# First attention and first mixture in one program per engine, with weights centred in PSUM

**Profile.** One profiled execution on the slowest core, in us unless ns is written; L12 is line 12 of the kernel. 1 busy time (PEld: TensorE's weight loads), 2 busy tenths in 40 slices (PEclk: granted clock), 3 DMA queues, 4 the chain that ended last, 5 costly groups with the idle time before them and its releaser, 6 DMA issues. The chain is left out here.

```text
span 1830.4 us, 37160 instructions
## 1 busy us (share of the span) xinstructions
PE 1507.4 (82%) x14066; PEld 786.8 (43%) x14138; DVE 1341.5 (73%) x2672; ACT 820.7 (45%) x1278; POOL 449.4 (25%) x469
## 2 busy tenths in 40 slices
PE   5769999999999579999999755887787856799993
PEld 3522222222222136666676644222222223577993
DVE  6736778776887678888888566999999956554432
ACT  2466666666666244444444263000001057656541
POOL 2340000000000015555555620000000122243565
PEclk9989999999999889999999966999999977899996
DMA  8543433343343470000000056322222000455795
GB/s 287 230 163 86 120 101 109 104 122 106 105 111 86 133 277 1 2 2 2 2 2 2 4 196 231 109 84 84 94 84 83 13 13 11 137 182 169 248 300 161
DMA packets 130164, 199.35 MB, mean 109 GB/s; under 512 B 35824, under 2 KB 83760, under 8 KB 128464
## 3 DMA queue, kind: packets, MB, share of 16 engines
q1 hardware_dynamic: 106928, 179.02, 29.8%
q10 hardware_dynamic: 18976, 9.70, 1.8%
q0 software_dynamic: 4096, 8.40, 1.6%
HBM read 109.50 MB, written 57.41 MB: 91 GB/s over the span
## 5 line engine op out<-in xcount | busy, mean ns | idle before, releaser
L655 ACT ACTIVATE arena<-ps 128x1024 f32<-128x1024 f32 x256 | 248.3, 1022 | 187.7 <-PE ps L582 187.7
L1236 DVE SCALAR_TENSOR_TENSOR arena<-arena,masks 128x1024 f32<-128x1024 f32 x256 | 320.4, 1321 | 6.2 <-PEq L1189 5.3
L1206 PE MATMUL ps<-arena 128*32 128x512 f32 x2048 | 244.7, 623 | 70.9 <-DVE arena L1236 70.9
L674 DVE TENSOR_SCALAR arena<-arena 128x1024 f32<-128x1024 f32 x256 | 170.4, 676 | 93.2 <-ACT arena L655 92.2
L1497 ACT ACTIVATE arena<-ps 128x512 f16<-128x512 f32 x256 | 152.2, 595 | 172.1 <-PE ps L1427 170.4
L1463 PEld LDWEIGHTS ps<-arena 128*128 128x128 f16 x3072 | 191.1, 98 | 60.0 <-DVE arena L1602 5.0
L1427 PE MATMUL ps<-arena 128*128 128x512 f16 x768 | 208.4, 382 | 6.4 <-DVE arena L1602 6.2
L1602 DVE SCALAR_TENSOR_TENSOR arena<-ps,arena 128x512 f16<-128x512 f32 x256 | 172.5, 685 | 55.4 <-ACT arena L1497 54.6
L1463 PE MATMUL ps<-arena 128*128 128x128 f16 x3072 | 210.9, 219 | 1.4 <-DVE arena L1602 0.7
L1715 POOL TENSOR_TENSOR arena<-arena 128x512 f32<-128x512 f32 (+2 forms) x192 | 157.2, 819 | 158.4 <-DVE arena L1661 147.7
L1206 PEld LDWEIGHTS ps<-arena 128*32 128x32 f32 x2048 | 62.5, 114 | 246.9 <-issue 127.2
(11 more groups left out here) (229 smaller groups left out, 2164.9 us busy)
## 6 DMA issues: line engine op xcount, KB each, us to landing
arena<-rec_rows SPq DMA_DIRECT2D x256, 128.0 KB, 2.7
arena<-arena SPq DMA_DIRECT2D x92, 320.0 KB
arena<-gat_rows SPq DMA_DIRECT2D x8, 2048.0 KB, 7.7
qk_parts<-arena SPq DMA_DIRECT2D x8, 1024.0 KB, 4.4
arena<-qk_parts SPq DMA_DIRECT2D x32, 256.0 KB, 2.8
gat_values<-arena SPq DMA_DIRECT2D x16, 512.0 KB, 2.7
arena<-gat_values SPq DMA_DIRECT2D x16, 512.0 KB, 8.5
sorted_x<-arena SPq DMA_DIRECT2D x12, 512.0 KB
```

The costliest lines, as they stand in the source:

```text
L655: nc.scalar.activation(weights(c, n), k.bank2(BANKS[2 * (n % 2)]), ACT.Exp, scale=SCALE).then_inc(exp_done, 1)
L674: nc.vector.tensor_scalar(p, p, E_LO, E_HI, ALU.max, ALU.min).then_inc(clip_done, 1)
L1206: last = nc.tensor.matmul(k.ps[h * HS:(h + 1) * HS, 4 * u + bank + half, :], w[:, u, c * P + h * HS:c * P + (h + 1) * HS], halves(pm[:, 4 ...
L1236: nc.vector.scalar_tensor_tensor(out=pm[:, 4 * (c % 2) + h, :], in0=rows[:, u, h, :], scalar=small[:, u, c * H + h:c * H + h + 1], in1=edg ...
```

**Starting point.**

| what | value |
|---|---|
| median of 3 runs | 1829.26 us (1828.68 to 1829.94) |
| the profiled execution | 1832.44 us |
| its span | 1830.4 us |
| TensorE (PE) busy | 1507.4 us, 82% |
| VectorE (DVE) busy | 1341.5 us, 73% |
| ScalarE (ACT) busy | 820.7 us, 45% |
| GpSimd (POOL) busy | 449.4 us, 25% |

**Computes.**

```python
def _L0_gnn_ref(x, adj_matrix, Wq, bq, Wk, bk, Wv, bv, Wo, bo, gamma, beta):
    ...
    scores = jnp.einsum('bhnd,bhjcd->bhnjc', q, kc) / jnp.sqrt(jnp.asarray(Dh, dtype=q.dtype))
    scores = jnp.clip(scores, -10.0, 10.0)
    scores = jnp.where(mask == 0, jnp.asarray(-10.0, scores.dtype), scores)
    attn = jax.nn.softmax(scores, axis=-1)
    ctx = jnp.einsum('bhnjc,bhjcd->bhnd', attn, vc)
    ...
    out = ctx @ Wo.T + bo
    out = out + x
    mu = jnp.mean(out, axis=-1, keepdims=True)
    var = jnp.mean(jnp.square(out - mu), axis=-1, keepdims=True)
    out = (out - mu) * jax.lax.rsqrt(var + EPS) * gamma + beta
    return out

def _L0_ffn_ref(x, Wg, bg, bias, W1, b1, W2, b2):
    ...
    gate_logits = x_flat @ Wg + bg + bias
    topk_vals, topk_idx = jax.lax.top_k(gate_logits, TOP_K)
    topk_w = jax.nn.softmax(topk_vals, axis=-1)
    combine = (jax.nn.one_hot(topk_idx, NUM_EXPERTS, dtype=x.dtype) * topk_w[..., None]).sum(axis=1)
    h = jax.nn.relu(jnp.einsum('td,edh->teh', x_flat, W1) + b1)
    y = jnp.einsum('teh,ehd->ted', h, W2) + b2
    out = jnp.einsum('ted,te->td', y, combine)
    return out.reshape(x.shape)

x = x + _L0_gnn_ref(_layernorm(x, axis=-1), adj, ...)
x = x + _L0_ffn_ref(_layernorm(x, axis=-1), ...)
```

**Modification.** The attention no longer has a block of its own. Its engine programs run at the head of the mixture's, which is given the last pieces of the attention (the last denominators, values, divisions, projection and norm) as functions in the dictionary `before`, and calls them between its own steps. The mixture's weights are fetched during the first batch. Its first statistics, the first two normalisations and the split of w2 are called in the last batch (`beside`). The centred weights are made by a product with `ident - 1/D` and a rank-one product with the bias row, both fp32 in PSUM, from where the high and low parts are taken. The tiles of the mixture share memory with the attention's, and its PSUM banks are others. The diff, cut to its core and without changes of indentation:

```diff
-def attention0(k, scr, buffers, experts_next):
+def attention0(k, scr, buffers):
...
                     round_trip(back(b, u, c, DEN_LAG), back(b, u, c, RECIP_LAG))
+                if is_first(b):
+                    beside(c)
...
+    return {
+        "sync": sync, "gpsimd": gpsimd, "tensor": tensor, "vector": vector, "scalar": scalar,
+        "weights_free": lambda eng: eng.wait_ge(exp_done, 4 * C * B + 2),
...
+        "denominators": lambda pe: denominators(pe, *g7), "project": lambda pe: project(pe, B - 1, g7[1], C * B + 1),
+        "values": lambda pe, c: values(pe, *(g6, g7)[c - (C - 2)]), "copy_den": lambda act: copy_den(act, *g7),
...
-            def sum_columns():
+            def centre_weights(part):
+                first, count, bank = WEIGHT_PARTS[part]
+                if part == 0:
+                    pe.wait_ge(ex.loaded, 16 * len(ex.loads))
                 pe.wait_ge(consts_made, E + 1)
-                for i in range(4):
-                    last = nc.tensor.matmul(k.ps[:, i, :], ones, ex.w1[:, i * 512:(i + 1) * 512], start=True, stop=True)
-                last = nc.tensor.matmul(k.ps[:, 4, 0:E], ones, ex.wg, start=True, stop=True)
+                    pe.wait_ge(w_step, 1)
+                    before["weights_free"](pe)
+                if part == 2:
+                    pe.wait_ge(w_step, 3)
+                for i in range(count):
+                    columns = slice((first + i) * 512, (first + i + 1) * 512)
+                    nc.tensor.matmul(k.ps[:, bank + i, :], centred, ex.w1[:, columns], start=True, stop=False)
+                    last = nc.tensor.matmul(k.ps[:, bank + i, :], inv_d[0:1, :], ex.b1[0:1, columns], start=False, stop=True)
                 last.then_inc(cols_summed, 1)
...
-            pe.wait_ge(ex.loaded, 16 * len(ex.loads))
-            sum_columns()
+            before["tensor"](pe, None)
+            centre_weights(0)
+            before["denominators"](pe)
+            turn(0)
+            centre_weights(1)
+            before["values"](pe, C - 2)
+            centre_weights(2)
+            centre_gate()
             for n in span:
...
+                    if n < 0 and s == 1:
+                        before["values"](pe, C - 1)
+                        turn(1)
+                    if n < 0 and s == 5:
+                        before["project"](pe)
...
+            before["scalar"](act, beside)
+            w1_high(0)
+            before["copy_den"](act)
+            x_high(0)
+            w1_high(1)
+            w1_high(2)
+            gate_high()
+            before["values_of"](act, C - 3)
...
-            def fold_biases():
...
+            def w1_low(part):
+                first, count, bank = WEIGHT_PARTS[part]
+                columns = slice(first * 512, (first + count) * 512)
+                dve.wait_ge(w_high, part + 2)
+                stt(out=w1[:, 1, columns], in0=k.ps[:, bank:bank + count, :].rearrange("p a n -> p (a n)"), scalar=WS1,
+                    in1=w1[:, 0, columns], op0=ALU.mult, op1=ALU.subtract).then_inc(w_step, 1)
...
+            def beside(c):
+                if c == 0:
+                    centre_matrix()
+                    statistics(0, 0)
+                    statistics(0, 1)
+                if c == 1:
+                    variance(0)
+                if c == 2:
+                    offsets(0)
+                    w2_low()
+
+            before["vector"](dve, beside)
+            before["reciprocal"](dve, C - 2)
+            w1_low(0)
+            before["divide"](dve, C - 3)
+            before["accumulate"](dve, C - 3)
+            x_low(0)
+            w1_low(1)
+            before["reciprocal"](dve, C - 1)
+            before["divide"](dve, C - 2)
+            before["accumulate"](dve, C - 2)
+            w1_low(2)
+            gate_low()
...
+                    if n < 0:
+                        if s == 1:
+                            x_low(1)
+                        if s == 2:
+                            before["divide"](dve, C - 1)
+                            before["accumulate"](dve, C - 1)
+                        if s == 7:
+                            before["add"](dve)
+                        if s in (8, 9):
+                            before["statistics"](dve, s - 8)
+                        if s == 10:
+                            before["variance"](dve)
+                        if s in (11, 12):
+                            before["centre"](dve, s - 11)
+                        if s in (13, 14):
+                            before["residual"](dve, s - 13)
...
-        attention0(k, scr, first, first_experts)
-        experts0(k, scr, first_experts)
+        experts0(k, scr, first_experts, attention0(k, scr, first))
```

More of the change, by code:

```diff
@@ L5 @@
+from collections import namedtuple
 from contextlib import ExitStack
@@ L435, in is_first, with is_last @@
     return isinstance(b, int) and b == 0
+def is_last(b):
+    return isinstance(b, int) and b == B - 1
 class Attention0Buffers:
@@ new lines, in sync, with store_den, load_den, store_rec @@
+    def sync(sp, beside):
+        sp.sem_inc(den_stored, 16)
+        sp.sem_inc(rec_stored, 16)
+        def store_den(b, u, c):
+            g = C * b + c
+            sp.wait_ge(den_copied, g + 2)
+            sp.dma_start(scr.den[c % 2], den[0:P:HS, :]).then_inc(den_stored, 16)
+        def load_den(b, u, c):
+            g = C * b + c
+            sp.wait_ge(den_stored, 16 * g + 32)
+            sp.dma_start(r_in[:], scr.den[c % 2].rearrange("h (a t) -> (h a) t", t=HS)).then_inc(den_loaded, 16)
+        def store_rec(b, u, c):
+            g = C * b + c
+            sp.wait_ge(recip_done, g + 1)
+            sp.dma_start(scr.rec[c % 2].rearrange("h (a t) -> (h a) t", t=HS), r_out[:]).then_inc(rec_stored, 16)
+        def load_rec(b, u, c):
+            g = C * b + c
+            sp.wait_ge(rec_stored, 16 * g + 32)
+            sp.wait_ge(ratio_done, g + 1)
+            for h in range(H):
+                sp.dma_start(r_rows[h * HS:(h + 1) * HS, c % 2, :],
+                             scr.rec[c % 2, h:h + 1, :].to_broadcast([HS, N])).then_inc(rec_loaded, 16)
+        def round_trip(newer, older):
+            if older:
+                store_rec(*older)
+            if newer:
+                store_den(*newer)
+            if older:
+                load_rec(*older)
+            if newer:
+                load_den(*newer)
+        def body(b, u, _):
+            for c in range(C):
+                if 2 <= c < 2 + LOADS and not isinstance(b, int):
+                    if c == 2:
+                        sp.wait_ge(pv_done, C * b + SLOTS)
+                    buffers.load(sp, b + 1, 1 - u, c - 2)
+                if c == 1 and not is_first(b):
+                    sp.wait_ge(y_added, b)
+                    sp.dma_start(xb[:, :], scr.xb[bass.ds(b - 1, 1)].rearrange("o p t -> (o p) t")).then_inc(xb_loaded, 16)
+                round_trip(back(b, u, c, DEN_LAG), back(b, u, c, RECIP_LAG))
+                if is_first(b):
+                    beside(c)
+        def last():
+            g6, g7 = tail(2)
+            round_trip(g7, g6)
+            round_trip(None, g7)
+            sp.wait_ge(y_added, B)
+            sp.dma_start(xb[:, :], scr.xb[B - 1]).then_inc(xb_loaded, 16)
+        Peeled.run(sp, body, last)
@@ new lines, in denominators @@
+    def denominators(pe, b, u, c):
+        g = C * b + c
+        pe.wait_ge(den_copied, g + 1)
+        if c == PROJECT_AT and not is_first(b):
+            pe.wait_ge(y_added, b + 1)
+        pe.wait_ge(clip_done, 4 * g + 4)
+        for half in range(2):
+            for h in range(H):
+                last = nc.tensor.matmul(k.ps[h * HS:(h + 1) * HS, DEN_BANK + half, :], k.ones[:],
+                                        pm[:, c % SLOTS, half, h, :], start=True, stop=True)
+        last.then_inc(den_done, 1)
@@ new lines, in values, with project @@
+    def values(pe, b, u, c):
+        g = C * b + c
+        pe.wait_ge(ratio_done, g + 2)
+        for half in range(2):
+            for h in range(H):
+                last = nc.tensor.matmul(k.ps[h * HS:(h + 1) * HS, CTX_BANK + half, :],
+                                        buffers.v[u][:, c * P + h * HS:c * P + (h + 1) * HS],
+                                        pm[:, c % SLOTS, half, h, :], start=True, stop=True)
+        last.then_inc(pv_done, 1)
+    def project(pe, b, u, copies):
+        pe.wait_ge(summed, (C - 1) * b + C - 1)
+        pe.wait_ge(den_copied, copies)
+        for i in range(C):
+            last = nc.tensor.matmul(k.bank2(DEN_BANK)[:, i * P:(i + 1) * P], ctx_sum[:, u, i * P:(i + 1) * P],
+                                    k.w0[:, 3, :], start=True, stop=True)
+        last.then_inc(o_done, 1)
@@ new lines, in tensor, with scores, body @@
+    def tensor(pe, beside):
+        pe.sem_inc(o_done, 2)
+        pe.sem_inc(pv_done, SLOTS)
+        def scores(b, u, half_b, c, half):
+            at = 4 * (C * b + c) + 2 * half
+            for h in range(H):
```

(218 more changed lines are left out.)

408 lines of the change are left out of this document (86 added, 322 removed).

**After the run.** The edit saved 0.84% of the run time.

The kernel after the change takes 1814.97 us (median of 4 runs, 1808.88 to 1819.40), the kernel before 1829.11 us (4 runs beside it, 1828.68 to 1829.94). The ratio is 0.9916, with a 95% interval of 0.9893 to 0.9939: 14.1 us faster. The profiled execution took 1819.40 us, with a span of 1817.6 us against 1830.4 us.

What follows compares the result with a forecast made beforehand. The seam was taken as bound by latency, not by any engine, with VectorE the limit after the change. Outputs starting at 657 to 659 instead of 676.8 gave about 18 us, hence 1811 us, between 1804 and 1820.

Steps and rivals of the forecast that it cites:

- The main cause: Seam of first attention and first mixture: latency-bound; with overlap, outputs start at about 657 to 659, not 676.8 us.
- the length of the hidden unit: Mixture's first hidden unit, from about 628 us: VectorE's 14.4, 8.6 and 2.4 us plus 3.6 idle make 29 us.
- The fp32 centring's total: Weight centring on TensorE: grows from 5.60 us to some 7 to 9 us by the rank-one bias products.
- The 2 us of delay: First attention's last batch: ends about 2 us later, as VectorE and ScalarE each take some 5 us more.
- The strongest way to a slower kernel: Last eight chunks: queued mixture work delays round trips, 3 us more each, no overlap gained, about 1835 us; slower 0.03.
- all that lies behind the seam: After the first output products: the mixture is unchanged and TensorE sets its pace; no loss was counted there.

Runs made afterwards that it cites:

- the later 14: Unchanged kernel before, 14 runs in a later session on one chip beside the follow-up experiments: 1827.6 to 1846.1 us, median 1835.8.

**Why the prediction was right, and which terms were off.**

**The main cause held.** The prediction said that the seam of the two layers was a chain of latencies and that running the attention's tail beside the mixture's first hidden unit would start the output products at 657 to 659 us instead of 676.8. They start at 657.8. From the last exponential to the first output product the kernel needs 46.9 us instead of 70.9, and this is what makes it faster: of these 24.0 us, 12.8 are left at the end of the profiled executions. With the tail put back ahead of the mixture's weights and hidden unit, in the otherwise same kernel, the distance was 58.8 us. So 11.9 us of the 24.0 come from the overlap, with all else in place, and 12.1 us from the rest of the change: early fetch, early norm and split of w2, centring in PSUM, no meeting of the engines between the layers. The runs don't divide these last 12.1 us further. With the tail serial, the stretch from the end of the tail's residual to the first hidden product is 13.7 us shorter than before the change (5.2 us instead of 18.9), and the hidden unit then takes 1.9 us more.

**VectorE set the length of the hidden unit, as forecast.** Its 14.4 us of work there, 8.6 us of the tail and 2.4 us of the last division and sum, with 3.6 us of idle time, were to make 29 us from about 628. The last weight columns were split at 626.88, and from 627 to 658 VectorE is busy for 25.67 of 31 us: the work was right to 0.3 us, the idle time came out at 5.3 us. The unit took 32.4 us with the tail in it and 21.0 with the tail ahead of it: 11.4 us more, for the 11.0 us that the tail and the last division and sum were to cost VectorE. From 638 to 649 TensorE waits again and again for VectorE's hidden low parts (L1674) or gates (L1718):

```profile
641.86 0.82 PE L1462 MATMUL ps<-arena 128*128 128x512 f16 x3 [1.42 <-DVE arena L1674]
644.00 0.82 PE L1462 MATMUL ps<-arena 128*128 128x512 f16 x3 [1.32 <-DVE arena L1674]
...
648.94 0.30 PE L1477 MATMUL ps<-ident_sb,arena 128*64 128x128 f32 x1 [2.67 <-DVE arena L1718]
```

Some of VectorE's own idle time is the wait for the last bias product:

```profile
654.54 0.49 PEld L1486 LDWEIGHTS ps<-arena 64*128 64x128 f32 x2 [2.17 <-DMA sorted_y<-arena]
654.57 2.04 PE L1486 MATMUL ps<-arena 64*128 64x512 f32 x2 [1.30 <-DVE x_res L1725]
656.54 0.13 PEld L1462 LDWEIGHTS ps<-arena 128*128 128x128 f16 x2 [1.50 <-issue]
656.54 1.46 PE L1462 MATMUL ps<-arena 128*128 128x512 f16 x3
656.65 0.69 DVE L1725 SCALAR_TENSOR_TENSOR x_res<-ps,x_res 128x512 f32<-128x512 f32 x1 [1.63 <-PE ps L1486]
```

In this timeline TensorE (L1486) waits for VectorE's add of the half before (L1725), and VectorE then waits 1.63 us for TensorE.

**The fp32 centring's total was right, by two errors that cancel.** The product that took 5.60 us before was to grow to 7 to 9 us on TensorE; its three parts ran from 612.09 to 616.35, 618.62 to 620.70 and 622.49 to 624.66, 8.5 us together. But the rank-one bias products, which were to add some 1.4 to 3.4 us, took as long as the centring products themselves, 1.12 us a pair against 1.10, and doubled the work. It fitted because the centring products alone came down from 5.60 us, at a granted clock of 0.65 over those 5.60 us, to about 4.2 us at a granted clock of 1.00, which the forecast hadn't counted on.

**The 2 us of delay were put in the wrong place and were too few.** The prediction charged the last batch, in which VectorE and ScalarE were to do some 5 us more work each. That work cost nothing: the merged kernel is 5.7 us behind at the first exponential of the last batch and 5.0 us behind at its last. The delay comes mostly from the first batch, which the sum left out. There the 1 MB of w2, in rows of 512 B, is fetched between two of the short trips of the denominators. The timeline of the SyncE queue in the merged kernel:

```profile
177.52 0.89 SPq L1320 DMA_DIRECT2D arena<-L_ffn_W  x1
180.86 0.37 SPq L529 DMA_DIRECT2D rec_rows<-arena  x1
181.35 0.60 SPq L519 DMA_DIRECT2D den_rows<-arena  x1
185.61 1.74 SPq L536 DMA_DIRECT2D arena<-rec_rows  x4
```

And VectorE in the same kernel, with its wait for what these loads bring:

```profile
190.09 1.23 DVE L677 TENSOR_TENSOR arena<-ps,arena 128x1024 f32<-128x1024 f32 x1 [3.72 <-DMA arena<-rec_rows]
```

The same chunk in the kernel before, on SyncE's queue and on VectorE:

```profile
178.79 0.36 SPq L522 DMA_DIRECT2D rec_rows<-arena  x1
...
180.42 1.74 SPq L529 DMA_DIRECT2D arena<-rec_rows  x4
...
184.61 1.22 DVE L691 TENSOR_TENSOR arena<-ps,arena 128x1024 f32<-128x1024 f32 x1 [0.59 <-DMA arena<-rec_rows]
```

In the merged kernel, the four loads of L536 wait until the store of L529 has landed. They were issued 4.75 us after it, where the same chunk before the change needed 1.63 us (178.79 to 180.42), and the division then waited 3.72 us instead of 0.59. With w2 fetched in the first chunk, ahead of all trips, the wait was gone and the stretch from the first exponential to the first batch's add was 4.2 us shorter. The bytes alone don't set this price: the 1 MB of w1, in rows of 8 KB, is also fetched between two trips, 3.6 us ahead of a store, and that store landed after 2.1 us, where the one behind w2 took 4.7. Whether the short rows make the difference wasn't tried. The Trainium skill, "SBUF — State Buffer", section "Can I just issue two DMAs to hit both halves?", says that all DMAs of a kernel land on the same 16 DMA engines. The trace agrees as far as it goes: a small store took 3.1 us longer to land behind the fetch of w2.

**The strongest way to a slower kernel didn't come about.** It was 3 us more in each chunk of the last batch, from mixture work queued ahead of the round trips. The batch took no longer than before: 57.8 us from its first exponential to its last, against 58.5. Its price of 1835 us doesn't follow from its terms either: 8 chunks of 3 us on 1829 us make 1853, and 1835 comes out only if the 18 us of gain, which it says are not there, are taken off again.

**Of the gain, 5.4 us were lost in the second attention, in the profiled pair.** The prediction took all that lies behind the seam as unchanged. The mixture nearly is: -19.0 us at its first output product, -17.6 at its last. The second attention has the same code, but in it one operation on GpSimd, a product of 128x1024 fp32 elements, takes either about 2.5 us or about 10 us from batch to batch. The timeline of GpSimd in the merged kernel:

```profile
1225.60 9.96 POOL L1183 TENSOR_TENSOR arena<-arena 128x1024 f32<-128x1024 f32 x1 [41.22 <-DMA arena<-gat_rec]
1270.56 2.58 POOL L1183 TENSOR_TENSOR arena<-arena 128x1024 f32<-128x1024 f32 x1 [35.00 <-DMA arena<-gat_rec]
```

And of VectorE at these two places:

```profile
1219.01 14.33 DVE L1233 SCALAR_TENSOR_TENSOR arena<-arena,masks 128x1024 f32<-128x1024 f32 x12
1237.77 1.22 DVE L1256 SCALAR_TENSOR_TENSOR arena<-arena 128x1024 f32<-128x1024 f32 x1 [4.43 <-ACT arena L1284]
...
1264.93 11.68 DVE L1233 SCALAR_TENSOR_TENSOR arena<-arena,masks 128x1024 f32<-128x1024 f32 x8
```

One of these last 8, in a window of its own:

```profile
1270.82 3.40 DVE L1233 SCALAR_TENSOR_TENSOR arena<-arena,masks 128x1024 f32<-128x1024 f32 x1
```

Where GpSimd is slow, VectorE runs its 12 operations at 1.19 us each, and then stands still for 4.43 us until the chain behind the product arrives. The product ends at 1235.56, 2.2 us after the last of the 12 (1233.34); in the last batch, where VectorE doesn't run this stream, the same product takes 2.35 us. So some 7.6 of its 10 us look like a wait until VectorE's run of operations was over. Where GpSimd is fast, one operation of VectorE, which starts 0.27 us behind the product, takes 3.40 us where the others take 1.27: VectorE lost 2.1 us to the 2.58 us product, and there is no wait later.

All 28 products beside this stream in four traces (the kernel before, the merged one, and it with the tail serial or w2 fetched first) look like this: 18 stretch one VectorE operation to 3.4 us, and the other 10, of 8.9 to 10.7 us, all end 2.2 us after VectorE's run. Which it is goes with a fraction of a microsecond. The 17 products under 2.8 us all had VectorE's next operation starting 0.08 to 0.44 us behind them; those ten, and one of 3.46 us, had it 0.04, 0.06 or 0.49 to 1.17 us behind them. This is read from the traces and was not tried by moving the product.

The same four traces, with 1, 3, 4 and 2 slow products, have a second attention of 339.7, 345.1, 349.8 and 342.7 us: on average 3.4 us for each slow product beyond the first, in steps of 2.4 to 4.7. The profiled kernel before had one, the merged one three. With the product on VectorE in both kernels, the second attention took 331.1 us in both, the kernel before 1819.4 us and the merged one 1802.5: 16.9 us apart, close to the 18 us that the prediction gave the change and to the 17.9 us by which the first two traces differ where the second attention starts.

**The total.** The predicted 1811 us lie 4 us below the measured 1815.0, inside the range of 1804 to 1820. Some of that is luck. The output products started at the forecast time because two misses cancel: the last exponential ended at 612.0 us where the forecast had 609, and the hidden unit was free 15.6 us later (627.6) where the forecast had 19. Behind the mixture the sum lacked the 5.4 us of the slow products, which some executions have and others not; the profiled execution of 1819.4 us is also the slowest of the four, and the other three have no trace. What stays open is how much of each run's time goes to slow products, and why the kernel before stayed within 1.3 us in the first four runs and ranged over 18.4 us in the later 14.

**What to carry to other kernels.**

Where one layer's latency-bound tail meets the next layer's weight preparation, look at the busy share of all engines in that stretch: joining the two programs gains what the tail's waits held, and the new length can be forecast as the sum of the work of the engine that becomes the limit. A fetch that is moved to a quiet place must be placed against the small transfers of that place; ahead of the first round trip w2 was nearly free, between two it cost 4 us. When one kernel's runs spread more than the other's, compare the lengths of stages that the change doesn't touch before putting the difference down to the change.

**What was not expected of the hardware.**

The same GpSimd product took 2.4 to 2.7 us (3.5 once) or 8.9 to 10.7 us beside the same stream of VectorE operations, and either outcome slowed one of the two engines: one VectorE operation took 3.40 us instead of 1.27, or the product ended only 2.2 us after VectorE's whole run of operations. Moving it to VectorE, where it took 1.2 us, made the kernel before 16.4 us faster than its median in the same session and left four runs of the merged one within 2.6 us. The Trainium skill, "SBUF — State Buffer", section "Who interferes with whom", says that a VectorE instruction with two SBUF inputs contends with a GpSimd instruction that reads SBUF. The trace agrees where GpSimd is fast, with 2.1 us lost by VectorE beside a product of 2.58 us. By the same section the lock is held for the whole instruction by whoever issued first; a product that waits through six to eight operations of VectorE, to the end of its run, waits longer than for one instruction, so the measurement goes beyond it.
